# Graph aggregation with Strassen visits: places for B12 in the ring of moving operands, another order on ScalarE, and first loads in halves

**Profiler page.** The page is one execution under the profiler, slowest core; times in us unless marked ns, Lnnn a source line. Parts: engine busy times, 40 slices in busy tenths (PEclk is TensorE's granted clock), DMA queues, the critical chain, the costliest instruction groups (busy, mean ns, idle before and its releaser), DMA issues.

```text
span 941.2 us, 14406 instructions
## 1 busy us (share of the span) xinstructions
PE 908.7 (97%) x3988; PEld 738.6 (78%) x3988; DVE 757.9 (81%) x1134; ACT 652.7 (69%) x890; POOL 201.6 (21%) x284
## 2 busy tenths in 40 slices
PE   6999999999999999999999999999999999999994
PEld 5778878888887878787778888878878788787883
DVE  6576788887879797898766788897888988889875
ACT  5786666667566666676777676777867778677774
POOL 3112212131222212121112112122131221312102
PEclk9999999999999999999999999999999999999997
DMA  9999979899897979799989999989989899898922
GB/s 151 147 129 115 98 95 106 87 115 88 114 99 102 103 99 105 123 115 130 159 108 123 121 131 102 141 110 126 148 96 138 110 124 154 93 135 113 129 71 108
DMA packets 100283, 109.67 MB, mean 117 GB/s; under 512 B 6944, under 2 KB 97312, under 8 KB 99104
## 3 DMA queue, kind: packets, MB, share of 16 engines
q0 software_dynamic: 71648, 74.47, 83.3%
q1 hardware_dynamic: 28336, 34.61, 11.6%
q10 hardware_dynamic: 272, 0.26, 0.1%
HBM read 293.86 MB, written 16.78 MB: 330 GB/s over the span
## 4 chain that ended last, share of the span: by engine, by line
PE 77%; DVE 7%; ACT 6%; issue 5%; DMA 3%; SPq 0%; DVEq 0%; ACTq 0%; POOLq 0%; POOL 0%
PE acc L389 62%; PE acc L357 9%; PE acc L334 3%; PE acc L336 3%; DVE s_ring L671 3%; DMA x_raw<-x 2%; ACT p_copies L493 2%; ACT s_ring L485 1%; ACT t_parts L457 1%; DVE p_copies L691 1%; DVE edges L665 1%; DVE c_sb L701 1%; DVE c_sb L696 1%; ACT c_sb L493 1%; DMA edges<-c_first 1%
## 5 line engine op out<-in xcount | busy, mean ns | idle before, releaser
L389 PE MATMUL acc<-s_ring,t_parts 128*128 128x512 f32 x3136 | 742.8, 394 | 4.6 <-DVE s_ring L671 2.5
L389 PEld LDWEIGHTS acc<-s_ring,t_parts 128*128 128x128 f32 x3136 | 586.4, 188 | 137.1 <-DVE s_ring L671 7.6
L671 DVE TENSOR_TENSOR s_ring<-edges 128x1536 fp32r<-128x1536 uint8 x224 | 393.5, 1757 | 109.8 <-PE acc L389 95.4
L478 ACT ACTIVATE s_ring<-edges 128x1024 fp32r<-128x1024 uint8 x224 | 237.1, 1059 | 171.1 <-PE acc L389 120.1
L213 POOL DMA_DIRECT2D edges<-adj x256 | 184.3, 727 | 645.4 <-DVE deg_bytes L680 359.5
L470 ACT ACTIVATE s_ring<-edges 128x1024 fp32r<-128x1024 uint8 x256 | 267.9, 1047 | 5.9 <-PE acc L389 3.6
L357 PE MATMUL acc<-s_ring,t_parts 128*128 128x512 f32 x384 | 102.8, 397 | 11.0 <-ACT s_ring L485 9.1
L680 DVE TENSOR_TENSOR deg_bytes<-deg_bytes,edges 128x512 uint16 (+1 forms) x256 | 107.4, 420 | 1.2
L357 PEld LDWEIGHTS acc<-s_ring,t_parts 128*128 128x128 f32 x384 | 71.8, 190 | 31.3 <-ACT s_ring L485 14.6
L665 DVE TENSOR_TENSOR edges<-edges 128x1024 uint16<-128x1024 uint16 x128 | 87.8, 686 | 3.5 <-DMA edges<-adj 2.6
L517 ACT ACTIVATE x_raw<-rows,neg_mean 128x256 f32<-128x256 f32 x56 | 28.6, 510 | 53.4 <-DVE neg_mean L734 53.4
(11 more groups left out here) (54 smaller groups left out, 317.6 us busy)
## 6 DMA issues: line engine op xcount, KB each, us to landing
edges<-adj POOLq DMA_DIRECT2D x256, 256.0 KB, 8.7
x_raw<-x SPq DMA_DIRECT2D x32, 256.0 KB, 7.3
c_first<-c_sb SPq DMA_DIRECT2D x8, 1024.0 KB, 3.9
x_raw<-x SPq DMA_DIRECT2D x56, 128.0 KB, 6.6
c_sb<-c_first POOLq DMA_DIRECT2D x14, 512.0 KB, 7.0
out<-rows SPq DMA_DIRECT2D x56, 128.0 KB, 5.7
edges<-c_first SPq DMA_DIRECT2D x1, 1024.0 KB, 7.2
out<-edges SPq DMA_DIRECT2D x8, 128.0 KB, 1.7
```

What stands on the lines that cost most here:

```text
L389: done = nc.tensor.matmul(acc[b][:, :], t_parts[:, t, part * PRODUCTS + f, :], s_ring[:, ring, s, :], start=(t == 0 and part == 0), stop=( ...
L478: nc.scalar.activation(s_ring[:, ring, S1:A22 + 1, :], edges[:, slot, 2:5:2, :], ACT.Copy).then_inc(converted, 1)
L671: nc.vector.tensor_tensor(s_ring[:, ring, S3:S4 + 1, :], edges[:, slot, 1:4, :], edges[:, slot, 0:3, :], ALU.subtract).then_inc(subtracted, 1)
```

**Starting point.**

| what | value |
|---|---|
| time, median of 3 (lowest to highest) | 940.02 us (939.79 to 943.73) |
| the profiled execution: its time, its span | 942.86 us, 941.2 us |
| TensorE (PE) matmul busy | 908.7 us, 97% |
| VectorE (DVE), ScalarE (ACT), GpSimd (POOL) busy | 757.9, 652.7, 201.6 us |
| DMA: software queue (edges and adding back), hardware queue (x, stores) | 83.3%, 11.6% of 16 engines' span |
| L357, matmuls of the two plain visits, 512 records | 142.9 us busy, 11.5 us idle before them |
| the same, idle until ACT s_ring L485 (convert_other) | 9.1 us of the 11.0 before the 384 that read t_parts |
| x_raw<-x, 256 KB loads, median from issue to landing | 7.3 us |
| edges<-adj, 256 KB loads, median from issue to landing | 8.7 us |

**Task.**

```python
# x: 8192 x 256 float32, adj: 8192 x 8192 int32 (0 or 1), U: 256 x 256
a = adj.astype(float32)
deg = sum(a, axis=0)
agg = einsum('ji,jd->id', a, x) / deg[:, None]
out = layernorm(x + relu(agg @ U.T), axis=-1)
```

**Change tried.**

- `b12` keeps four places (pairs 0 to 3 of a pass) and the other twelve pairs get places in the S3 and S4 parts of `s_ring`, which plain visits do not use, six in each ring position. No place is used twice in a plain visit.
- In a plain step ScalarE runs `split_sums` (odd steps) or nothing before `convert_other`, and `split_b12` and `split_blocks` (even steps) after it.
- The first load of edges is issued as two halves, the half that holds A11 and A12 first. The loads for slots 2 to 7 are issued after x of pairs 2 and 3 has landed.
- 14 instead of 10 warm-up matmuls.

```diff
-    WARM_UP = 10
+    WARM_UP = 14
...
-    B12_RING = 4
+    B12_OWN, B12_RING = 4, 6
...
+        def b12_places(first, count):
+            if first < B12_OWN:
+                return b12[:, first:first + count]
+            ring, k = (first - B12_OWN) // B12_RING, (first - B12_OWN) % B12_RING
+            return s_ring[:, ring, S3:S4 + 1, :].rearrange("p b c -> p (b c)").rearrange(
+                "p (k h d) -> p k h d", h=2, d=P)[:, k:k + count]
...
-            for t in range(SLOTS):
+            for k in (1, 0):
+                pool.dma_start(edges[:, 0, k:k + 5:4, :], adj[0:2 * P, k * H:(k + 1) * H].rearrange(
+                    "(q p) c -> p q c", p=P)).then_inc(first_half_loaded if k else edges_loaded[0], 16)
+            load_edges(0, 1, 1, False)
+            pool.wait_ge(pairs_loaded[2], 32)
+            for t in range(2, SLOTS):
                 load_edges(0, t, t, False)
...
# split_b12 on ScalarE
-                if pair % STEPS >= B12_RING:
-                    act.wait_ge(multiplied, products(pair // STEPS * CHUNKS, pair % STEPS + count - 1 - B12_RING, 7))
-                nc.scalar.activation(b12[:, slots_of(g, B12_RING), 0, :], x_raw[:, slots_of(g, RAWS), RAW_B12, :],
+                if pair >= STEPS + B12_OWN:
+                    ring = (pair % STEPS - B12_OWN) // B12_RING
+                    act.wait_ge(multiplied, products(LAST, STEPS - RING + ring, 7))
+                nc.scalar.activation(b12_places(pair % STEPS, count)[:, :, 0, :], x_raw[:, slots_of(g, RAWS), RAW_B12, :],
...
# convert_plain
-                act.wait_ge(edges_loaded[slot], v * (16 * STEPS // SLOTS) + (16 * (t // SLOTS) + 16))
+                if t == 0 and not wait_ring:
+                    act.wait_ge(first_half_loaded, 16)
+                else:
+                    act.wait_ge(edges_loaded[slot], v * (16 * STEPS // SLOTS) + (16 * (t // SLOTS) + 16))
...
# plain_visit on ScalarE
+                    if g is not None and t % 2 == 1:
+                        split_sums(g)
+                    convert_other(v, t, before or t >= RING)
                     if g is not None and t % 2 == 0:
                         split_b12(g)
                         split_blocks(g)
-                    if g is not None and t % 2 == 1:
-                        split_sums(g)
-                    convert_other(v, t, before or t >= RING)
```

More of the change, by code:

```diff
@@ L131, in x_last @@
             return x_last_first[:, m] if m < TILES // 2 else x_last_second[:, m - TILES // 2]
-        b12 = sbuf("b12", [P, B12_RING, 2, P], fp32r)
+        b12 = sbuf("b12", [P, B12_OWN, 2, P], fp32r)
+        def b12_places(first, count):
[4 more added lines that the diff above has]
+                "p (k h d) -> p k h d", h=2, d=P)[:, k:k + count]
         ones = sbuf("ones", [P, 2], bf16)
@@ L161, in build_graph_norm @@
         edges_loaded = [sem(f"edges_loaded{r}") for r in range(SLOTS)]
+        first_half_loaded = sem("first_half_loaded")
         added = sem("added")
@@ L353, in plain_visit @@
                             if f == B12:
-                                block_of_x = b12[:, t % B12_RING, part, :]
+                                block_of_x = b12_places(t, 1)[:, 0, part, :]
                             else:
@@ L484, in convert_other @@
                     act.wait_ge(multiplied, products(v, t - RING, 7))
+                elif t == 0:
+                    act.wait_ge(edges_loaded[slot], 16)
                 nc.scalar.activation(s_ring[:, ring, A21:A22 + 1, :], edges[:, slot, 0:5:4, :],
@@ L636, in split_b12 @@
             def split_b12(g):
-                ring = slots_of(g, B12_RING)
+                pair, count = GROUPS[g]
+                places = b12_places(pair % STEPS, count)
                 dve.wait_ge(t_high, SPLITS * g + 1)
-                nc.vector.tensor_tensor(b12[:, ring, 1, :], x_raw[:, slots_of(g, RAWS), RAW_B12, :],
-                                        b12[:, ring, 0, :].bitcast(fp32), ALU.subtract).then_inc(t_ready, 1)
+                nc.vector.tensor_tensor(places[:, :, 1, :], x_raw[:, slots_of(g, RAWS), RAW_B12, :],
+                                        places[:, :, 0, :].bitcast(fp32), ALU.subtract).then_inc(t_ready, 1)
             def flat(blocks):
@@ L658, in split_sums, with add_edges @@
                                         ALU.subtract).then_inc(t_ready, 1)
-            def add_edges(v, t):
+            def add_edges(v, t, first=False):
                 slot = t % SLOTS
+                if first:
+                    dve.wait_ge(first_half_loaded, 16)
                 for k in range(2):
@@ L764, in plain_visit @@
                     if t % 2 == 0:
-                        add_edges(v, t)
+                        add_edges(v, t, not before and t == 0)
                         if g is not None:
```

**Effect.** Change in run time: -0.53%.

The changed kernel takes 937.36 us (median of 16 runs, 936.20 to 938.62); the kernel before takes 942.76 us in 16 runs on the same chips (939.79 to 943.97). The ratio is 0.9947, with a 95% interval of 0.9939 to 0.9955: faster by 0.5%, where about 1% was forecast.

The account below looks back on a forecast made before the run. Both plain visits were taken to run on TensorE at 0.227 us per record. Gains of 5 + 4.3 + 3.3 + 1.5, about 14 us, less 4 us of new waits, gave 930.5 us, range 925.5 to 935.5.

Parts of the forecast that it names:

- 5 us of periodic waits in the first visit: First plain visit: TensorE's waits behind the copy of B12 and the A21/A22 conversion on ScalarE go, saving about 5 us.
- 4.3 in the second: Second plain visit: the same periodic waits go, saving 4.3 us in full, as ScalarE idles for PE and DMA is less pressed.
- 3.3 for a gap at the start: Start of first visit: conversion no longer stands behind x, so TensorE's gap of about 3.3 us should go.
- 1.5 for slow matmuls behind it: First visit after the start gap: matmuls at a granted clock of 0.83 return to full pace, saving 1.5 us.
- about 4 for new waits: First visit: full DMA engines and x groups loaded only after earlier splits bring back 4 us of new waits.
- stays near 9.9 us: Start: the first matmul, bound by ScalarE's splits, was claimed to stay near 9.9 us.
- the strongest way to the other side: First visit: six held loads start some 7 us later, DMA never catches up, visit loses 7 us; 943 us in all.

**Why the prediction was wrong.**

The forecast was 930.5 us (925.5 to 935.5), a gain of 9.5 us on 940.02. It added 5 us of periodic waits in the first visit, 4.3 in the second, 3.3 for a gap at the start and 1.5 for slow matmuls behind it, and took off about 4 for new waits. The measured time is 937.36 us, 6.9 us over the forecast: 2.7 us because the kernel before takes 942.76 and not 940.02, and 4.1 because the gain was 5.4 us. Taken from 942.76, the forecast gain would still have given 933.3 us.

**The main cause is a wait that the forecast left out.** It said that the first matmul, bound by ScalarE's splits, stays near 9.9 us. It came at 15.19 us. ScalarE may not begin the first visit before GpSimd has set the constants `ones` and `eps`, and these two memsets stood in GpSimd's order behind the six loads that the change holds until x has landed: x at 9.33 us, 4.28 us for six issues, the memsets, and ScalarE starts at 14.08 us after 5.21 us of waiting. With the two memsets alone moved ahead of that wait, the first product came at 9.68 us and the kernel took 934.41 us against 942.42 of the kernel before, a gain of 8.0 us (ratio 0.9913) instead of 5.4. So this wait accounts for 2.6 to 3 of the 4.1 us that the gain fell short. The 934.41 us lie inside the range forecast, by 1.1 us. With the new start alone on the kernel before, the time rose by 4.9 us (ratio 1.0051). The place of the memsets and the wait for them could be read before the run: the memsets stand right below the loop of held loads, and ScalarE's wait for both of them (`act.wait_ge(consts_ready, 2)`) right ahead of its first visit, both in lines that the change left as they were. The Trainium skill says of the engines' queues (TensorE: Matmul & The Clock Gate, section "Architectural detail: the array is 16× 32×32, not 1× 128×128") that ScalarE and VectorE, and GpSimd in each of its processors, take instructions strictly first in, first out; the trace agrees for GpSimd, the memsets at 13.89 and 13.93 us follow the last of six issues.

**The gap of 3.3 us and the slow matmuls of 1.5 us did not go.** The forecast took both away. The gap of 3.17 us inside the first step went, and a longer one of 6.50 us came ahead of it. The first visit, free of any later wait, still took 61.10 us for matmuls that take 58.0 us at the steady pace: 3.1 us were lost, nearly all in its first 18 matmuls (15.19 to 22.17 us, 2.9 us over the steady pace), at a granted clock of 0.54 from 10 to 20 us and 0.94 in the next ten. TensorE had finished its warm-up matmuls at 8.69 us and stood idle until 15.19. With the memsets first the stretch from 10 to 20 us ran at 1.00.

**The periodic waits went, as forecast.** About 5 us in the first visit was right in mechanism and size: by the starts of its matmuls against the steady pace, the kernel before lost 3.3 us there in the gap, 1.6 in slow matmuls and 4.9 in the periodic waits, and in the changed kernel all 256 matmuls follow each other. Conversion first and places without reuse, with the start of before, took 935.34 us against 942.42, a gain of 7.1 us: they alone give about the whole measured gain or more.

**Four microseconds of new waits in the first visit were forecast, but they showed only where the start was early.** In the changed kernel there were none after the first product, so what the forecast named as the strongest way to the other side, held loads that starve the first visit and a time of 943 us, did not come either. That the late start hid the new waits is read from the runs with the early one. With the memsets first, the visit took 63.18 us, 5.1 over the steady pace, and ended at 72.86 us, 5.4 us before that of the kernel before, where the forecast had 5.8 (5 + 3.3 + 1.5 - 4). So the mechanism, a loop of loads of x of 10.3 to 10.6 us and the splits behind them, was sized about right. It also means that the 5.5 us by which the late start delayed the first product cost 3.4 us at the end of the visit. With the start of before, whose first ten matmuls lost 1.7 us to the slow clock, the visit ended no later (72.65 us): the loop of loading x set its end in both.

**The second visit's 4.3 us went, but 1.5 us of new waits came that the forecast put at nothing; it gained 2.9.** The forecast let this visit "give its part in full", with "ScalarE idle for PE and DMA less pressed", as it was in the kernel before. By the starts of its matmuls that kernel was late six times by 0.7 us, 4.3 in all, and none of these is left. Two waits are new. ScalarE had used its idle time there for the splits ahead of the conversion; put behind, they push its chain of copies back, and TensorE's wait for the last copy grew from 0.49 to 1.53 us. With that one split put back the wait was 0.49 us again, though the time was 938.62 us, no better. And loads of x took longer to land in the faster visit: median 7.0 us and at most 10.6, against 5.0 and 7.4 before, so that ScalarE waited 7.0 us for x where it had waited 15.0 us for TensorE. Of that, 0.5 us reached TensorE in the changed kernel. In other executions of the same order it was 2.3 us (with the memsets first and with the split put back, landings of at most 11.7 and 11.9 us) or nothing (with the start of before, at most 9.0 us), so this part of the visit varies.

**What stays open.** How much of the late start's cost is the slow clock alone: with 27 instead of 14 warm-up matmuls TensorE still idled 4.37 us and the kernel took 938.11 us. Whether holding six loads and halving the first is worth anything once the memsets stand first: 934.41 us with, 935.34 without, intervals overlapping. The last 1 us of the difference between the two traces (4.78 us at the end of the second plain visit, 5.8 at the end of the program) arose in the last 36 us, behind the last long run of matmuls, which began 4.73 us earlier than before (900.28 against 905.01 us), and was not traced to a cause.

**What to carry to other kernels.**

When a wait is put into an engine's stream, follow everything behind it in that stream, unchanged lines too, and ask who waits for each: here two memsets of 0.12 us, which the change did not touch, cost 3 us of 942. An early start and a faster stage are each worth only what the next limit leaves: once the waits for places were gone, the loop of loading x became the limit, and of 5.5 us of earlier start 3.4 us arrived. Idle time of a helper engine may be doing useful ordering: before moving its work out of such a gap, check what then lies between it and the next thing that the bottleneck waits for.

**What the runs showed of the hardware.**

TensorE's pace fell to half after an idle time shorter than the 3.17 us in which the forecast saw it. In the changed kernel, after 6.50 us, the first ten matmuls took 4.43 us (records from 15.19 to 19.62 us), where ten take 2.27 us at the steady pace; with the start of before and the new order, after only 2.33 us, the first ten took 3.98 us (9.72 to 13.70 us), and the granted clock of the stretch from 10 to 20 us was 0.83. In the kernel before, after 1.94 us, the first eight matmuls ran at the steady pace. With the memsets first, the warm-up matmuls ran on until 9.65 us, the first product followed at 9.68, and the stretch had 1.00. Each is one execution, and no run varied the idle time alone, so they give no limit.

The small warm-up matmuls ran at two paces, 0.21 us a record at first and 0.11 later, and the moment of the change differed between executions: after about 3.4 us of warm-up in one, 4.3 to 5.1 in four, and not within the 6.31 us of the one with the memsets first. So 28 records took 5.35 us in one kernel and 6.31 in another, and 54 took 8.62 us. The granted clock read 1.00 in all of this time, so here it does not show the slower pace. A warm-up that is to bridge a given time must be sized by its quicker pace.

Loads of x landed more slowly in the faster visits, with the same bytes: medians of 5.0 and 4.4 us in the two kernels with the old order (63.4 and 63.5 us for the second plain visit), 6.7 to 7.3 us in the five with the new one (60.1 to 62.4 us), while edges were loaded on the other queue at a DMA share of about 1. The Trainium skill (DMA: Bandwidth & Descriptors, section "Queues, rings and completion order") says that each DMA engine serves the queues it has work for in turn, packet by packet; that fits two queues that slow each other, but no run here varied one queue's load alone.
